# Attention's sum: an edge's logit as the larger of two sums that already hold the maximum

## What was changed

The per-node table now holds, for each head, `u - top` and `0.2 u - top`, where `u` is the node's own part and `top` the largest leaky logit; before it held `u` and `top`. The gather stage writes each row's shares twice, once as they are and once times 0.2. Since the leaky slope is the larger of a sum and 0.2 times that sum, the shifted logit is the larger of two plain sums: GpSimd adds 40 numbers a row in place of 20, VectorE takes the maximum of the halves, and GpSimd's subtraction falls away. A stored row grows from 36 to 40 columns. The buffers' waits follow the new order.

```diff
--- before.py
+++ after.py
@@ -1168,7 +1168,7 @@
 
 
 HEADS = 4
-XA = F + HEADS
+XA = F + 2 * HEADS
 ATT_SLOPE = 0.2
 BIG = 1e30
 
@@ -1352,7 +1352,9 @@
     def rows_act(act, i, j):
         g = SLOTS * i + j
         act.wait_ge(s["shares"], ONE + g + 1)
-        nc.scalar.copy(cut(m["rows"][j][:, :], t=T)[:, :, F:XA], shares()).then_inc(s["shares_out"], 1)
+        rows = cut(m["rows"][j][:, :], t=T)
+        nc.scalar.copy(rows[:, :, F:F + HEADS], shares())
+        nc.scalar.activation(rows[:, :, F + HEADS:XA], shares(), ACT.Copy, scale=ATT_SLOPE).then_inc(s["shares_out"], 1)
         act.wait_ge(s["shares_out"], ONE + g + 1)
         act.dma_start(m["rows_dram"][bass.ds(g, 1)].rearrange("g p c -> (g p) c"), m["rows"][j][:, :]).then_inc(s["rows_out"][j], 16)
 
@@ -1415,7 +1417,7 @@
     pieces = lambda k: m["u_l"][:, :].rearrange("p (b k q) -> p b k q", k=PIECES, q=U_L)[:, :, k, :]
     own = lambda j: m["ps"][(0, 1, 2, 4, 5)[j]][:, 0:T * OWN]
     of_edge = lambda j: cut(m["owned"][j][:, :], t=T)
-    bent = lambda j: cut(m["bent"][j][:, :], t=T)
+    slopes = lambda j: cut(m["slopes"][j][:, :], t=T)
     shifted = lambda j: cut(m["shifted"][j][:, :], t=T)
 
     def at(i, j, off):
@@ -1472,7 +1474,7 @@
         g = SLOTS * i + j
         dve.wait_ge(s["owned"], ONE + g + 1)
         if not (isinstance(i, int) and i == 0):
-            dve.wait_ge(s["shifted"], ONE + g - SLOTS + 1)
+            dve.wait_ge(s["logits"], ONE + g - SLOTS + 1)
         nc.vector.tensor_reduce(of_edge(j), own(j).rearrange("p (t k q) -> p t q k", t=T, k=PIECES), AX.X, ALU.add).then_inc(s["united"], 1)
 
     def logits_pool(pool, i, j):
@@ -1480,17 +1482,12 @@
         g = SLOTS * i + j
         pool.wait_ge(s["united"], ONE + g + 1)
         pool.wait_ge(s["row_in"][j], 16 * (i + 1))
-        nc.gpsimd.tensor_tensor(bent(j), of_edge(j)[:, :, 0:HEADS], cut(m["x_rows"][j][:, :], t=T)[:, :, F:XA], ALU.add).then_inc(s["logits"], 1)
+        nc.gpsimd.tensor_tensor(slopes(j), of_edge(j), cut(m["x_rows"][j][:, :], t=T)[:, :, F:XA], ALU.add).then_inc(s["logits"], 1)
 
     def bend_dve(dve, i, j):
 
         dve.wait_ge(s["logits"], ONE + SLOTS * i + j + 1)
-        nc.vector.scalar_tensor_tensor(bent(j), bent(j), ATT_SLOPE, bent(j), ALU.mult, ALU.max).then_inc(s["bent"], 1)
-
-    def shift_pool(pool, i, j):
-
-        pool.wait_ge(s["bent"], ONE + SLOTS * i + j + 1)
-        nc.gpsimd.tensor_tensor(shifted(j), bent(j), of_edge(j)[:, :, HEADS:U_L], ALU.subtract).then_inc(s["shifted"], 1)
+        nc.vector.tensor_tensor(shifted(j), slopes(j)[:, :, 0:HEADS], slopes(j)[:, :, HEADS:U_L], ALU.max).then_inc(s["shifted"], 1)
 
     def dve_turn(dve, i, j):
         if there(i, j, 1):
@@ -1507,8 +1504,6 @@
     def pool_turn(pool, i, j):
         if there(i, j, 0):
             weigh_pool(pool, i, j)
-        if there(i, j, 1):
-            shift_pool(pool, *at(i, j, 1))
         if there(i, j, 2):
             logits_pool(pool, *at(i, j, 2))
 
@@ -1600,7 +1595,8 @@
             of_heads = lambda a: a[:, :].rearrange("p (b h) -> p b h", h=HEADS)
             link(nc.vector.tensor_tensor(m["top"][:, :], m["top"][:, :], m["u"][:, :], ALU.add))
             link(nc.vector.scalar_tensor_tensor(both[:, :, HEADS:U_L], of_heads(m["top"]), ATT_SLOPE, of_heads(m["top"]), ALU.mult, ALU.max))
-            link(nc.vector.tensor_copy(both[:, :, 0:HEADS], of_heads(m["u"])))
+            link(nc.vector.tensor_tensor(both[:, :, 0:HEADS], of_heads(m["u"]), both[:, :, HEADS:U_L], ALU.subtract))
+            link(nc.vector.scalar_tensor_tensor(both[:, :, HEADS:U_L], of_heads(m["u"]), ATT_SLOPE, both[:, :, HEADS:U_L], ALU.mult, ALU.subtract))
             for k in range(PIECES):
                 link(nc.vector.tensor_copy(pieces(k), both))
                 if k < PIECES - 1:
@@ -2467,12 +2463,12 @@
                 sb("acc", NB * (HF + HEADS), into=inner); sb("total", NB * HEADS, into=inner); sb("slab", SLAB * P, into=inner)
                 sb("slab_turned", SLAB * P, into=inner); sb("sb_w_in", F, into=inner); sb("sb_bias", F, into=inner)
                 sb("both", NB * U_L, into=inner); sb("u_l", NB * PIECES * U_L, BF16, into=inner)
-                for name, cols, dt in (("rows", T * (HF + HEADS), F32), ("x_rows", T * XA, F32), ("key_row", T * P, F32), ("shifted", T * HEADS, F32), ("owned", T * U_L, F32), ("bent", T * HEADS, F32),
+                for name, cols, dt in (("rows", T * (HF + HEADS), F32), ("x_rows", T * XA, F32), ("key_row", T * P, F32), ("shifted", T * HEADS, F32), ("owned", T * U_L, F32), ("slopes", T * U_L, F32),
                                        ("onehot", T * P, F32), ("hot_turned", T * P, BF16), ("own_block", PIECES * U_L, BF16)):
                     m[name] = [inner.enter_context(nc.sbuf_tensor(f"{name}_{nc.next_id()}", [P, cols], dt)) for j in range(SLOTS)]
                 stage_attention_sum(nc, m, sems(
                     "att_sum", "to_root rooted weights step going slab turned flipped result result_out windows tops owned "
-                    "united logits bent shifted exped hot", "weighed row_in key_in picked added summed hot_turned"))
+                    "united logits shifted exped hot", "weighed row_in key_in picked added summed hot_turned"))
         with ExitStack() as scope:
             sb("keys", COLS, into=scope); m["onehot"] = [scope.enter_context(nc.sbuf_tensor(f"onehot_{nc.next_id()}", [P, T * P], F32)) for k in range(3)]
             with ExitStack() as inner:
```

## What the kernel has to compute

```python
hp = jnp.einsum('nf,hfo->hno', h, w)
a_src = jnp.einsum('hnf,f->hn', hp, w_src)
a_dst = jnp.einsum('hnf,f->hn', hp, w_dst)
e = a_src[:, src] + a_dst[:, dst] + fc_b[0]
e = jax.nn.leaky_relu(e, negative_slope=0.2)
seg_max = jax.ops.segment_max(e.T, src, num_segments=n)
e = jnp.exp(e - seg_max.T[:, src])
seg_sum = jax.ops.segment_sum(e.T, src, num_segments=n)
att = e / seg_sum.T[:, src]
msg = att[:, :, None] * hp[:, dst, :]
agg = jax.vmap(lambda m: jax.ops.segment_sum(m, src, num_segments=n))(msg)
out = agg.mean(axis=0) + bias
```

## Baseline

| | before |
|---|---|
| median of 3 runs | 27010.08 us |
| lowest and highest | 26976.15 and 27017.17 us |
| the profiled execution | 27019.1 us, span 27017.3 us |
| busy, whole span | PE 79%, VectorE (DVE) 64%, GpSimd (POOL) 62%, ScalarE (ACT) 18% |
| 18000 to 19000 us, in the attention sum | DVE 1000.00 us, POOL 932.19 us, PE 740.42 us, ACT 215.78 us; granted TensorE clock 1.00 |
| 15000 to 16000 us, in the gather stage | PE 969.64 us, POOL 738.89 us, DVE 660.57 us, ACT 144.75 us; granted TensorE clock 0.59 |

### Profiler output for the unedited kernel

The page is one execution under the profiler, slowest core; times in us unless marked ns, Lnnn a source line. Parts: engine busy times, 40 slices in busy tenths (PEclk is TensorE's granted clock), DMA queues, the critical chain, the costliest instruction groups (busy, mean ns, idle before and its releaser), DMA issues. The chain is left out here.

```text
span 27017.3 us, 595207 instructions
## 1 busy us (share of the span) xinstructions
PE 21391.1 (79%) x151931; PEld 13665.6 (51%) x151932; DVE 17379.2 (64%) x42864; ACT 4760.5 (18%) x12722; POOL 16734.3 (62%) x18307
## 2 busy tenths in 40 slices
PE   8777777677777899964799999967577777777777
PEld 6444444222222899951577777666433333333333
DVE  9411111666666444422466666679789999999998
ACT  4111111111111111111111111112122222222222
POOL 0577777677777777776577777679544444444443
PEclk9655555555555555555565555589799999999999
DMA  2211111333333111110433333477444433343443
GB/s 66 40 31 31 31 31 31 55 53 53 53 53 52 34 36 35 36 22 2 71 79 78 79 79 80 72 145 211 130 99 94 95 94 94 94 94 94 95 94 88
DMA packets 2742496, 1893.84 MB, mean 70 GB/s; under 512 B 1726619, under 2 KB 2207129, under 8 KB 2739878
## 3 DMA queue, kind: packets, MB, share of 16 engines
q1 hardware_dynamic: 1990758, 1336.42, 20.1%
q0 software_dynamic: 516000, 217.22, 7.3%
q10 hardware_dynamic: 234400, 322.98, 4.8%
HBM read 1625.81 MB, written 243.62 MB: 69 GB/s over the span
## 5 line engine op out<-in xcount | busy, mean ns | idle before, releaser
L2246 POOL DMA_INDIRECT rows_x<-x_table,index x3125 | 3040.4, 973 | 4610.9 <-DMA index<-in_src 3848.3
L1380 POOL DMA_INDIRECT rows<-x_table,index x3625 | 3450.6, 952 | 1533.5 <-issue 1258.1
L178 PE MATMUL banks<-rows,onehot 128*128 128x33 f32 (+1 forms) x14440 | 3384.4, 411 | 986.1 <-DVE onehot L112 536.0
L578 POOL DMA_INDIRECT rows<-x_table,index x3125 | 2948.3, 943 | 1852.7 <-DMA index<-in_src 928.1
L178 PEld LDWEIGHTS banks<-rows,onehot 128*128 128x128 f32 x14440 | 3215.9, 330 | 1284.9 <-issue 1284.2
L869 POOL DMA_INDIRECT bucket_pairs<-pair,place_int x3125 | 2995.7, 959 | 1033.4 <-issue 952.3
L730 POOL DMA_INDIRECT rows<-x_table,index x3125 | 2951.4, 944 | 1019.8 <-issue 952.0
L1290 DVE CUSTOM_DVE_ANT_0 junk<-banks,mask 128x320 f32<-128x320 f32 x5800 | 2550.7, 486 | 1579.9 <-PE banks L1325 1559.7
L154 DVE TENSOR_TENSOR acc<-acc,banks 128x33 f32 (+1 forms) x1444 | 297.6, 206 | 3282.5 <-PE banks L178 3282.5
L1325 PE MATMUL banks<-x_turned,vectors_wide 32*128 32x320 f32 x11600 | 2188.4, 728 | 0.0
L112 DVE SCALAR_TENSOR_TENSOR onehot<-keys,starts,banks 128x640 f32<-128x640 f32 x1444 | 1270.7, 880 | 1389.4 <-issue 1389.4
(11 more groups left out here) (419 smaller groups left out, 35881.6 us busy)
## 6 DMA issues: line engine op xcount, KB each, us to landing
key_row<-key_rows SPq DMA_DIRECT2D x1450, 320.0 KB
h<-hidden_dram SPq DMA_DIRECT2D x10000, 40.0 KB
key_row<-dst_rows SPq DMA_DIRECT2D x625, 320.0 KB
rows<-x_table,index POOLq DMA_INDIRECT x9875
a_dram<-a ACTq DMA_DIRECT2D x625, 160.0 KB
a<-a_dram ACTq DMA_DIRECT2D x625, 160.0 KB
rows_dram<-rows ACTq DMA_DIRECT2D x725, 90.0 KB
x_rows<-rows_dram SPq DMA_DIRECT2D x725, 90.0 KB
```

The source lines that it names most:

```text
L178: mm = nc.tensor.matmul(m["ps"][7][:, 0:width], m["onehot"][j % 3][:, t * P:(t + 1) * P], rows[:, t, :], start=t == 0, stop=t == T - 1)
L578: nc.gpsimd.indirect_dma_start(out=m["rows"][j][:, t * W:t * W + F], out_offset=None, in_=m["x_table"], in_offset=bass.IndirectOffsetOnAxi ...
L1380: nc.gpsimd.indirect_dma_start(out=m["rows"][j][:, t * XA:t * XA + F], out_offset=None, in_=m["x_table"], in_offset=bass.IndirectOffsetOnA ...
L2246: nc.gpsimd.indirect_dma_start(out=m["rows_x"][j][:, t * F:(t + 1) * F], out_offset=None, in_=m["x_table"], in_offset=bass.IndirectOffsetO ...
```

## A guess before measuring

The prediction took the GpSimd-VectorE loop to set the attention sum's 1.99 us turn. With 24 us for the logit add and a few in the gather, it summed 27010 + 20 = 27030 us, range 26940 to 27080.

## Timing with the edit

Run time stayed within half a per cent, up by 0.11%.

The changed kernel takes 27027.35 us (median of 40 runs, 26994.08 to 27075.97), the kernel before 26991.28 us (40 runs beside them): the ratio is 1.0011, 95% interval 1.0006 to 1.0016. It is slower by 0.11%, or 30 us (interval 16 to 43; the two medians lie 36 us apart), clear of the noise and within 0.2%.

What follows compares the result with a forecast made beforehand.

Steps and rivals of the forecast that it cites:

- GpSimd and VectorE hold each other up in a loop: Attention sum: each 1.99 us turn loops through product, held leaky step, reduction, one-hot, held logit add and next product.
- The deleted subtraction returns nothing: Attention sum: GpSimd's deleted 0.23 us shift lies inside time the logit add would wait anyway, so it returns nothing.
- The maximum of two SBUF operands is held as the leaky step was: Attention sum: VectorE's maximum, still 20 elements out, stays held by GpSimd's product like the leaky step, 484 ns median.
- The logit add costs 0.03 us a turn more, 24 us in all: Attention sum: GpSimd's add grows from 20 to 40 elements at 1.7 ns each, 24 us over 725 turns.
- A few us at most in the gather: Gather stage: one more small ScalarE operation per group and rows a ninth larger cost a few us at most.
- The way to the other side: Attention sum: unheld maximum or logit add before one-hot returns 0.15 to 0.25 us a turn; chance of over 0.2% faster 0.19.

## Review

### Why the prediction was right

**The time and its direction.** The forecast was 27030 us, 20 us more than before and most likely within 0.2%. Measured were 27027.35 us against 26991.28, a ratio of 1.0011. That 27030 lies within 3 us of it is partly luck: the forecast started from 27010 us, the median of three runs, 19 us above that of 40, and it put the growth at 20 us, where 30 were measured (36 between the medians). Its own terms, 24 us in the attention sum and a few in the gather, already come to more than the 20 that it added. The cause of the measured outcome is the width of GpSimd's logit add in the attention sum: with the add alone back at 20 elements (the slope is then missing from the logits), all else of the change kept, the kernel took 26987.78 us (0.9997 of before) and the stage 1469.0 us, where before has 1468.7 and the change 1499.8.

**"GpSimd and VectorE hold each other up in a loop."** Right. The loop was: GpSimd's product of 1.26 us, VectorE's small step held by it, VectorE's reduction, its transposed one-hot, GpSimd's logit add held by that, and the next product. The small step (the leaky slope before, the maximum now) ends 0.03 us after the product before and after the change; its median of 484 and 527 ns stands against 178 ns when it is free. With the maximum as a reduction that has one SBUF operand it took 189 ns, the stage lost 139 us, and the kernel ran in 26889.39 us, 0.9958 of before. The second hold, of the logit add by the one-hot, is shown by the trace of the changed kernel: started 0.15 or 0.24 us behind the one-hot, the add ends 0.12 us after it both times, and in the two turns at the end of the stage that have the add but no transposed one-hot it takes 0.27 us in place of 0.51. I made no run that takes this second hold away in every turn.

The Trainium skill, in "SBUF — State Buffer", section "Who interferes with whom", says that a VectorE instruction with two SBUF inputs contends with a GpSimd instruction that reads SBUF, that a VectorE instruction in a two-port mode contends with GpSimd, and that a tensor_reduce never contends on trn2. The trace agrees: 527 ns for the maximum of two SBUF operands, 189 ns for the reduction, 507 ns for the add beside the one-hot against 268 at least. Whether the one-hot, which compares one SBUF tensor with a number for each partition, runs in a two-port mode the profile doesn't show; that it holds the add is measured, why it does isn't shown here.

**"The deleted subtraction returns nothing."** Right. Put back into the changed kernel (229 ns, 725 times), it left the time at 27031.79 us (1.0014 of before, against 1.0011 without it) and the stage at 1500.5 us, against 1499.8 without it. It lay in the time in which the next GpSimd operation waits for the reduction and the one-hot anyway. In the two turns at the end of the stage that have no transposed one-hot it does count: 1.93 and 1.94 us with it against 1.80 without.

**"The maximum of two SBUF operands is held as the leaky step was."** Right: 484 ns in the median before, and 484 again with the plain maximum and the narrow add. In the change it is 527 because the product, at whose end it is let go, starts about 43 ns later behind the one-hot.

**"The logit add costs 0.03 us a turn more, 24 us in all."** Right in kind, too small by a quarter. I priced 20 elements at 1.7 ns each from the slope between the 640-element product and the 20-element add. Measured are 43 ns more when it is held (464 to 507), 2.2 ns an element, and 46 at its shortest (222 to 268). That is 0.043 us a turn and 31 us over 725 turns, where the stage grew by 31.1.

**"A few us at most in the gather."** None can be seen: its stores span 4773.7 us before and 4756.0 after, and the kernel with the narrow add, which has the wider rows and the second copy too, took 0.9997 of before. Its interval (32 us less to 16 more) leaves room for a few us, so the term isn't refuted.

**The way to the other side**, a maximum that isn't held or an add that gets in ahead of the one-hot, for 26870 us: it didn't come about. The plain maximum still has both operands in SBUF and was held, and the add, with no subtraction ahead of it, waited 0.31 us for VectorE's reduction and started 0.15 us behind the one-hot, which VectorE takes up straight after the reduction. With a maximum that has one SBUF operand the kernel ran at 26889.39 us, 138 us under the change where the price was 160, so the price was about right.

### What to carry to other kernels

Where two engines hold each other up, walk the turn from end to end and ask which operation ends just behind one of the other engine. An operation deleted inside such a wait is worth nothing (here 166 us of GpSimd), while 20 elements more in the operation that closes the loop cost their full time in every turn. An operation's smallest duration set against its median gives the hold away, and changing its kind of operands (a reduction over pairs for a maximum of two tensors) can be worth more than removing a neighbour.

### What the runs showed of the hardware

- VectorE busy for 1000.00 of 1000 us in the attention sum was not full. With the hold gone it did 542 or 543 turns in that millisecond in place of 491, in 957.39 us of busy time.
- Two spans can overlap in the profile without a hold that shows: with the subtraction put back, its 0.23 us begin 0.04 us ahead of the one-hot, yet neither is longer for it (229 ns in the median against 228 at least; the one-hot 539 ns in the mean with it and 537 without).
- GpSimd's add took 222 or 224 ns at its shortest for 20 elements a partition and 259 to 268 for 40, some 1.8 to 2.3 ns an element; the slope from the 20-element add to the 640-element product (1257 ns) is 1.7. The product is another operation, so no run here shows whether its kind or its length makes the difference.
- Not every VectorE operation holds GpSimd's logit add. Beside the transposed one-hot (0.54 us, written as bf16 from an f32 tensor in SBUF) the add of 40 elements a partition took 0.51 us; beside the one-hot for TensorE's sum (0.81 us, one operand in SBUF and one in PSUM) it took 0.27.
